# Product loads, slots and lists re-ordered at the two ends of the routed stage of a cross-attention and mixture-of-experts kernel

### What does this kernel compute?

```python
# 16 batches of 128 rows of 128; 8 heads of 64; 16 experts, hidden 256, top 3
x = x + xattn(layernorm(x), ctx)               # softmax(q k^T / 8) v Wo + bo
h = layernorm(x)
raw_gate = softmax(h @ gate)                   # 16 experts
mask = one_hot(top_k(raw_gate, 3)).sum()
g = mask * raw_gate; g = g / max(sum(|g|), 1e-12)
hidden = relu(einsum("btd,edh->bteh", h, W1) + b1)
expert_out = einsum("bteh,ehd->bted", hidden, W2) + b2
x = x + einsum("bte,bted->btd", g, expert_out)
```

### What does the change do?

Three things change. First, a product load of two batches waits for a number of scattered tiles instead of all 63. TensorE sums the counts after every second batch (they are kept in `earlier_even`), VectorE works from them, between tile steps, the last tile that can hold a row of the pair, and SyncE reads three limits for each pair of batches, for buffers 0 to 7, 8 to 14, and 15. A limit so moves in steps of 8, 7 and 1 tiles, and is never under 16 tiles. All eight loads are on SyncE's queue and all eight stores on ScalarE's. Second, `slots(11)` moves on VectorE from the first half of step 15 to the end of step 14, and `lists_of(11)` on GpSimd from step 15 to behind the steps, which is the same place in GpSimd's order but for the instructions around it. Third, `dests` of batches 13, 14 and 15 are issued further ahead of the lists that read them.

```diff
...
         e_inv = [sb(f"e_inv{p}", [P, 1]) for p in range(2)]
         chosen = [sb(f"chosen{p}", [P, TOP_K, E]) for p in range(2)]
         mask = [sb(f"mask{p}", [P, E], BF16) for p in range(2)]
-        earlier = [sb(f"earlier{p}", [P, E], BF16) for p in range(2)]
+        earlier_even = sb("earlier_even", [P, B // 2 + 1, E], BF16)
+        earlier_odd = sb("earlier_odd", [P, E], BF16)
+        most = sb("most", [P, NF], I32)
+        most_tiles = sb("most_tiles", [P, NF], I32)
+        most_f = sb("most_f", [P, NF])
+        within = sb("within", [P, NF, E])
+        within_rest = sb("within_rest", [P, NF, E])
+        last_tile = sb("last_tile", [P, NF])
+        limit_i = sb("limit_i", [P, NF, 4], I32)
+        limit_s = sb("limit_s", [P, NF, 4], I32)
+        limit = sb("limit", [P, NF, 4], I32)
         place = [sb(f"place{p}", [P, E]) for p in range(2)]
         placed = [sb(f"placed{p}", [P, TOP_K, E]) for p in range(2)]
         slot = [sb(f"slot{p}", [P, TOP_K], I32) for p in range(2)]
...
         fill_base_ready = sem("fill_base_ready")
         fill_at_ready = sem("fill_at_ready")
         hot_ready = sem("hot_ready")
+        limit_step = sem("limit_step")
         table_ready = sem("table_ready")
         t_full = sem("t_full")
         full_step = sem("full_step")
         full_hot_ready = sem("full_hot_ready")
         own_ready = sem("own_ready")
-        t_taken = sem("t_taken")
         taken_ready = sem("taken_ready")
         t_tab_a = sem("t_tab_a")
         table_a_ready = sem("table_a_ready")
...
         def is_tile(s):
             return 0 <= s < TILES
+        def earlier(b):
+
+            return earlier_odd[:, :] if b % 2 else earlier_even[:, b // 2, :]
+
         def landed(eng, b):
             if b >= ROWS:
...
         def fin(g):
             return slice(g * FIN, (g + 1) * FIN)
-        def load_products(eng, first):
-
-            for j in bufs:
-                eng.wait_ge(y_out[j], 16 * len(range(j, TILES, BUFS)))
-            for g in range(first, NF, 2):
-                eng.dma_start(prod_sb[:, fin(g), :, :],
-                              results[g * FIN * N * TOP_K:(g + 1) * FIN * N * TOP_K, :].rearrange(
-                                  "(b n k) d -> n b k d", b=FIN, k=TOP_K)).then_inc(y_in[g], 16)
+        def load_product(eng, g):
+            eng.dma_start(prod_sb[:, fin(g), :, :],
+                          results[g * FIN * N * TOP_K:(g + 1) * FIN * N * TOP_K, :].rearrange(
+                              "(b n k) d -> n b k d", b=FIN, k=TOP_K)).then_inc(y_in[g], 16)
         block = ctx.enter_context(nc.Block())
...
                 sp.wait_ge(xt_in[s % BUFS], 16 * (s // BUFS))
                 load_tile(s)
-            load_products(sp, 0)
+            sp.wait_ge(limit_step, 12)
             for g in range(NF):
-                sp.wait_ge(sum_ready, g + 1)
-                sp.dma_start(out_v[:, fin(g), :], x1[:, fin(g), :]).then_inc(out_done, 16)
+                low = sp.value_load(limit[0:1, g, 0:1], min_val=16, max_val=16 * 4)
+                high = sp.value_load(limit[0:1, g, 1:2], min_val=16, max_val=16 * 4)
+                last = sp.value_load(limit[0:1, g, 2:3], min_val=16, max_val=16 * 3)
+                for j in bufs:
+                    sp.wait_ge(y_out[j], low if j < BUFS // 2 else high if j < BUFS - 1 else last)
+                load_product(sp, g)
+            for j in bufs:
+                sp.wait_ge(y_out[j], 16 * len(range(j, TILES, BUFS)))
             sp.wait_ge(out_done, 16 * NF)
         @block.gpsimd
...
             nc.gpsimd.memset(before[:, :], 1.0).then_inc(cast_ready, 1)
             nc.gpsimd.memset(zero[:, :], 0.0).then_inc(zeroed, 1)
             nc.gpsimd.memset(ones[:, :], 1.0).then_inc(const_ready, 1)
-            nc.gpsimd.memset(earlier[0][:, :], 0.0).then_inc(const_ready, 1)
+            nc.gpsimd.memset(earlier_even[:, 0, :], 0.0).then_inc(const_ready, 1)
             nc.gpsimd.iota(expert_i[:, :], [[1, E]], base=0, channel_multiplier=0).then_inc(cast_ready, 1)
             def rstd1_of(g):
...
                                       dest_i[:, b:b + 1, :].rearrange("p a k -> p k a")).then_inc(dest_ready, 1)
             def step(i, p):
-                if live(i - 4):
+                if live(i - 4) and i < B - 1:
                     lists_of(i - 4)
                 if live(i - 1) and i < B - 1:
                     rstd_of(i - 1)
...
                 pool.indirect_dma_start(results, bass.IndirectOffsetOnAxis(ap=xt[s][:, DEST:DEST + 1].bitcast(I32), axis=0),
                                         yg[j][:, :], None).then_inc(y_out[j], 16)
+            lists_of(B - 5)
             dests(B - 4)
+            dests(B - 3)
             row_is_whole(B - 4)
             list_k(B - 4, 0)
             rstd_of(B - 2)
             list_k(B - 4, 1)
+            dests(B - 2)
             list_k(B - 4, 2)
-            dests(B - 3)
             row_is_whole(B - 3)
             list_k(B - 3, 0)
             rstd_of(B - 1)
             list_k(B - 3, 1)
             list_k(B - 3, 2)
-            dests(B - 2)
-            lists_of(B - 2)
+            row_is_whole(B - 2)
+            list_k(B - 2, 0)
             dests(B - 1)
+            list_k(B - 2, 1)
+            list_k(B - 2, 2)
             scatter(0)
             scatter(1)
             pool.wait_ge(fill_at_ready, 1)
...
             bring_rows(B - 1)
             for s in range(7, TILES + LAG2):
                 tile_step(s)
-            load_products(act, 1)
+            for g in range(NF):
+                act.wait_ge(sum_ready, g + 1)
+                act.dma_start(out_v[:, fin(g), :], x1[:, fin(g), :]).then_inc(out_done, 16)
         @block.vector
         def _(dve):
...
                     nc.vector.tensor_reduce(mask[p][:, :], chosen[p][:, :, :].rearrange("p k e -> p e k"), AX_X,
                                             ALU.add).then_inc(mask_done, 1)
                 dve.wait_ge(mask_done, b + 1)
-                nc.vector.tensor_tensor(earlier[1 - p][:, :], earlier[p][:, :], mask[p][:, :], ALU.add).then_inc(earlier_done, 1)
+                nc.vector.tensor_tensor(earlier(b + 1), earlier(b), mask[p][:, :], ALU.add).then_inc(earlier_done, 1)
             def landed_before(b):
...
                     whole_xn2(i - 2)
                 if is_step(i, SURE + 3):
                     full_before()
-                if live(i - 4):
+                if live(i - 4) and i < B - 1:
                     slots(i - 4)
                 if is_step(i, SURE + 3):
                     full_places()
...
                     count_full()
                 if live(i - 1):
                     first_residual(i - 1)
-                if is_step(i, B - 1):
+                if i >= B - 2:
                     slots(i - 3)
                 if live(i - 2):
                     top_values(i - 2)
...
             choose(B - 1)
             dve.wait_ge(earlier_done, B)
             nc.vector.tensor_copy(earlier_p[:, :, :],
-                                  earlier[B % 2][:, :, None].to_broadcast([P, E, P // PART])).then_inc(repeated, 1)
+                                  earlier(B)[:, :, None].to_broadcast([P, E, P // PART])).then_inc(repeated, 1)
             tile_step(6)
             dve.wait_ge(t_cnt, 1)
             dve.wait_ge(fill_base_ready, 1)
             places(B - 1, o_ps[:, E:2 * E])
             nc.vector.tensor_tensor(fill_at[:, :], o_ps[:, 3 * E:3 * E + 1], fill_base[:, :], ALU.add).then_inc(fill_at_ready, 1)
             nc.vector.tensor_scalar(filled[:, :], o_ps[:, 2 * E:3 * E], float(P - 1), None, ALU.add).then_inc(filled_done, 1)
+            with nc.allow_low_precision(reason="whole numbers below 2 ** 24"):
+                nc.vector.tensor_reduce(most[:, :], o_ps[:, 2 * P:2 * P + NF * E].rearrange("p (g e) -> p g e", g=NF), AX_X,
+                                        ALU.max).then_inc(limit_step, 1)
             slots(B - 1)
             dve.wait_ge(filled_done, 1)
...
             dve.wait_ge(t_tab, 1)
             nc.vector.tensor_copy(table[0:1, :, EARLY:TILES],
                                   o_ps[0:1, 0:2 * REST].rearrange("p (a t) -> p a t", a=2)).then_inc(table_ready, 1)
-            for s in range(11, EARLY):
-                tile_step(s)
+            tile_step(11)
+            dve.wait_ge(limit_step, 1)
+            nc.vector.tensor_scalar(most[:, :], most[:, :], float(P - 1), None, ALU.add).then_inc(limit_step, 1)
+            dve.wait_ge(limit_step, 2)
+            nc.vector.tensor_scalar(most_tiles[:, :], most[:, :], P.bit_length() - 1, None, ALU.arith_shift_right).then_inc(limit_step, 1)
+            tile_step(12)
+            dve.wait_ge(limit_step, 3)
+            nc.vector.tensor_copy(most_f[:, :], most_tiles[:, :]).then_inc(limit_step, 1)
+            dve.wait_ge(limit_step, 4)
+            nc.vector.tensor_tensor(within[:, :, :], most_f[:, :, None].to_broadcast([P, NF, E]),
```

(26 more changed lines are left out.)

### Where does the old version spend its time?

One profiled execution on the slowest core, in us unless ns is written; L12 is line 12 of the kernel. 1 busy time (PEld: TensorE's weight loads), 2 busy tenths in 40 slices (PEclk: granted clock), 3 DMA queues, 4 the chain that ended last, 5 costly groups with the idle time before them and its releaser, 6 DMA issues.

```text
span 251.4 us, 6047 instructions
## 1 busy us (share of the span) xinstructions
PE 209.2 (83%) x1777; PEld 178.7 (71%) x1777; DVE 176.1 (70%) x688; ACT 161.7 (64%) x608; POOL 140.0 (56%) x184
## 2 busy tenths in 40 slices
PE   7889889999999999999966879999999999930000
PEld 6658778888988888988755768899999989820000
DVE  3388899898888898888995677555565556520096
ACT  5388678988888988888862445666666666630000
POOL 5302251554557655557547577777777777777100
PEclk9999999999999999999997999999999999985555
DMA  6930995112332212510126115467471111111595
GB/s 192 238 90 16 354 325 134 48 47 79 85 87 84 60 40 82 161 34 33 34 66 159 36 53 210 113 156 183 121 180 63 55 53 52 55 52 52 152 377 159
DMA packets 31711, 28.73 MB, mean 114 GB/s; under 512 B 4176, under 2 KB 29136, under 8 KB 31296
## 3 DMA queue, kind: packets, MB, share of 16 engines
q1 hardware_dynamic: 24672, 17.06, 24.8%
q0 software_dynamic: 3696, 8.40, 9.5%
q10 hardware_dynamic: 3312, 2.90, 3.9%
HBM read 17.90 MB, written 10.44 MB: 113 GB/s over the span
## 4 chain that ended last, share of the span: by engine, by line
PE 60%; DVE 17%; DMA 6%; POOL 6%; issue 4%; ACT 4%; SPq 1%; POOLq 0%; DVEq 0%
PE s_ps L1166 6%; PE o_ps L1194 5%; PE s_ps L1214 5%; PE q_ps L1221 5%; PE o_ps L1214 5%; PE q_ps L1129 4%; PE k_ps L1221 4%; PE oT_ps L1177 4%; PE k_ps L1129 4%; DVE x L1112 4%; PE v_ps L1144 4%; ACT prob L616 3%; POOL results L565 3%; DVE smax L744 2%; PE v_ps L1230 2%
## 5 line engine op out<-in xcount | busy, mean ns | idle before, releaser
L524 POOL DMA_INDIRECT lists<-xrow,slot x48 | 55.1, 1148 | 41.4 <-DVE xrow L772 28.3
L565 POOL DMA_INDIRECT results<-yg,xt x63 | 60.4, 958 | 19.1 <-issue 13.7
L616 ACT ACTIVATE prob<-s_ps,nmax 128x128 f32<-128x128 f32 x128 | 45.3, 371 | 12.9 <-DVE nmax L748 12.9
L630 ACT ACTIVATE yg<-y_sb,xt 128x128 f32<-128x128 f32 x63 | 25.3, 402 | 28.5 <-DVE y_sb L806 28.1
L744 DVE TENSOR_REDUCE smax<-s_ps 128x4 f32<-128x512 f32 x32 | 22.0, 688 | 7.5 <-PE s_ps L1166 7.5
L616 ACT ACTIVATION_READ_ACCUMULATOR prob<-s_ps,nmax 128x1 f32 x128 | 26.8, 209 | 0.0
L1214 PE MATMUL s_ps<-w_sb,hidT 128*128 x144 | 22.6, 279 | 0.7 <-DVE y_sb L806 0.5
L1019 DVE TENSOR_TENSOR prob<-prob,rsum 128x512 f32<-128x512 f32 x32 | 22.1, 692 | 1.1
L1112 DVE TENSOR_TENSOR x<-x,prod_sb 128x256 f32<-128x256 f32 x24 | 9.6, 423 | 16.6 <-DMA prod_sb<-results 16.0
L1214 PEld LDWEIGHTS s_ps<-w_sb,hidT 128*128 128x128 f32 x144 | 19.0, 192 | 1.7 <-issue 1.3
L540 POOL TENSOR_TENSOR rstd<-ve,neg_half 128x1 f32<-128x1 f32 x16 | 9.5, 596 | 18.7 <-DVE ve L926 18.4
(11 more groups left out here) (175 smaller groups left out, 529.3 us busy)
## 6 DMA issues: line engine op xcount, KB each, us to landing
w_sb<-in_L_ffn_W SPq DMA_DIRECT2D x32, 128.0 KB, 2.5
xt<-lists SPq DMA_DIRECT2D x63, 65.0 KB, 2.0
b_sb<-in_L_ffn_b SPq DMA_DIRECT2D x1, 2048.0 KB, 9.5
prod_sb<-results SPq DMA_DIRECT2D x4, 384.0 KB, 6.6
prod_sb<-results ACTq DMA_DIRECT2D x4, 384.0 KB, 7.7
b_sb<-in_L_ffn_b SPq DMA_DIRECT2D x1, 1024.0 KB, 12.3
out<-x SPq DMA_DIRECT2D x8, 128.0 KB, 2.5
results<-yg,xt POOLq DMA_INDIRECT x63, 2.2
```

The lines of the kernel that those rows point to most:

```text
L524: pool.indirect_dma_start(lists, bass.IndirectOffsetOnAxis(ap=slot[b % 2][:, k:k + 1], axis=0), xrow[b % ROWS][:, k, :], None).then_inc(li ...
L565: pool.indirect_dma_start(results, bass.IndirectOffsetOnAxis(ap=xt[s][:, DEST:DEST + 1].bitcast(I32), axis=0), yg[j][:, :], None).then_inc ...
L616: last = nc.scalar.activation(prob[p][:, g, c, :], s_ps[g][:, c, :], ACT.Exp, bias=nmax[p][:, g, c:c + 1], scale=SCALE, accum_out=psum_row ...
L630: nc.scalar.activation(yg[k % BUFS][:, :], y_sb[k % 2][:, :], ACT.Copy, scale=xt[k][:, GATE:GATE + 1]).then_inc(yg_ready, 1)
```

### How fast was the old version?

| what | value |
|---|---|
| median of 3 runs | 251.26 us |
| the profiled execution's own time | 253.17 us |
| its span | 251.4 us |
| TensorE busy | 209.2 us (83%) |
| VectorE busy | 176.1 us (70%) |
| ScalarE busy | 161.7 us (64%) |
| GpSimd busy | 140.0 us (56%) |
| mean granted clock of TensorE | 0.939 |
| DMA traffic | 28.73 MB, mean 114 GB/s |

### What was predicted before the run?

GpSimd sets the pace at the end, with landing, products, additions and store in series behind it. Overlapped additions and loads end near 234 us, the 2.2 us store gives 236, DMA sharing adds 0.5: forecast 236.5 us, range 233.5 to 243.5.

### Faster or slower?

The edit saved 4.1% of the run time.

The changed kernel takes 241.66 us (median of 4 runs, 241.08 to 242.71) against 252.23 us before (4 runs, 250.8 to 253.39): a ratio of 0.9589, 95% interval 0.9549 to 0.963, or 10.6 us less by the medians and 10.4 by the ratio.

A forecast was written before the change was run, and what follows sets the result against it.

The forecast's parts named there:

- Additions run behind the last bias, beside the scatters.: Kernel's end: early pairs' additions run from 223.0 us while GpSimd scatters; eight of 1.27 us reach 233.2.
- 56 of 63 tiles suffice, so no pair waits for the last scatter.: Kernel's end: rows fill about 56 of 63 tiles; tile 55 is issued seven scatters before the last, at 223.7 us.
- The rival of a slower kernel: Last 61 scatters: product loads stretch 1.27 us to 1.6, adding 20 us, ending near 256; slower by over 1%: 0.02.
- Products 4.1 us behind the landing of tile 55: Last product loads: tile 55 landed about 226.8 us, products in VectorE's reach at 231, near 232 for the last pair.
- The front is worth 0.5 us.: Front: GpSimd's waits of 2.85 us for batch 11 and 0.28 for its own copy; 0.5 us counted for all.
- the wait of 2.36 us for batch 15's variance: Front: GpSimd waits again, 2.36 us, for batch 15's variance, so only 0.5 us is counted there.
- The store of the last pair ends the kernel, at 236 us.: Kernel's end: additions and loads end together at about 234 us; the 2.2 us store brings the end to 236.
- a case that did not come, over 56 tiles in use: Kernel's end: last two or three pairs wait for the last scatter; 234.9 plus 4.1, 2.5 and 2.2 gives 243.7 us.

The follow-up runs named there:

- both kernels with seven scatters fewer: Changed kernel without scatters of tiles 56 to 62: 238.21 us, ratio 0.9467; the same with 24 limits read ahead of all product loads: 236.3 us, ratio 0.9401.

### Why was the prediction right, and by how much its steps missed?

The main cause of the gain: product additions no longer wait for the last scatter. With the product loads and stores alone changed, and slots, lists and copies left in their old places, the kernel takes 244.17 us, a ratio of 0.9658 (0.9596 to 0.9719): by the ratios 8.6 us of the 10.4. With slots, lists and copies alone changed it takes 251.2 us, a ratio of 0.9937 (0.9897 to 0.9977), 1.6 us. The two add up within their intervals.

- **Additions run behind the last bias, beside the scatters.** The prediction let them start at 223.0 us. They started at 220.42, and six of eight pairs were added without a wait; VectorE's wait for products fell from 16.02 to 3.8 us. Right.
- **56 of 63 tiles suffice, so no pair waits for the last scatter.** Right: the last product load was issued at 229.27 us, before the last scatter (229.54) was.
- **The rival of a slower kernel, product loads that stretch GpSimd's 1.27 us per scatter to 1.6.** It did not come: the last 61 scatters stood 1.26 us apart after the change as before it, and the longest of all 63 took 1.11 us in place of 0.96.
- **Products 4.1 us behind the landing of tile 55, which the prediction put at 226.8 us, and so near 231 and 232 us.** The load itself was sized right (3.9 us), its issue was not. The last load went out at 229.27 and its products were there at 233.2: SyncE reads three limits and passes sixteen waits for every pair, and loads that could go together went 2.9 us apart. With the 24 limits read ahead the last load went out 3.3 us earlier, at 225.94 us, but took 5.76 us. The landing at 226.8 does not follow from the trace before, either: an issue at 223.7 and the 2.4 us that the last scatter took there give 226.1.
- **The front is worth 0.5 us.** Near right for the order, blind to TensorE's clock. With the front alone changed the kernel takes 1.6 us less, but only 0.5 to 0.9 us less where executions of like mean clock are compared (252.24 against 252.78 us, 250.17 against 251.08). The prediction took the wait of 2.36 us for batch 15's variance as a wall that the earlier lists would run into. The wall itself can move. The chain to that variance passes GpSimd (batch 14's scaling behind batch 12's list) and then TensorE, whose clock was at half for most of 135.5 to 139 us (granted 0.52) behind 2.0 us of idling. With that idle time filled by seven matmuls, and nothing else changed, the clock was 1.00 there and the kernel took 251.01 us, a ratio of 0.9954 (0.992 to 0.9989). The clock is not a fixed gift of the change. With the front alone changed it fell again (0.59), with nothing but the limits read ahead it was at half from 130 to 136 us in the same order of slots and lists, and the one execution of the changed kernel with a mean clock of 0.953 took 242.71 us where those at 0.962 to 0.966 took 241.08 to 241.7. In the two profiles the last scatter came 3.0 us earlier; about 1.5 us of that go with the clock, 0.8 with the order, and 0.7 were there ahead of all that was changed.
- **The store of the last pair ends the kernel, at 236 us.** This is the step that failed. The last store had landed at 236.4, nearly where the sum had it, and the span went on to 240.0. GpSimd's closing DRAIN ended it, 9.3 us behind its last indirect DMA. With the seven last scatters left out, whose tiles hold no rows, that DRAIN ended at 230.3, the span fell to 236.1 and the time to 238.21 us (251.34 for the kernel before, measured beside it), a ratio of 0.9467 (0.9404 to 0.9529) where the changed kernel has 0.9589 (0.9549 to 0.963). And with the limits read ahead but all scatters kept, the additions ended 1.5 us earlier and the time stayed (ratio 0.9593, 0.9527 to 0.9659). Before the change the same DRAIN ended at 242.7, hidden under additions that ran to 249.2.
- **Span and time.** The prediction built its sum on the span, and forecast a time with it; an execution takes 1.7 us more than its span. Together with the 3.6 us to the DRAIN's end it makes up the 5.2 us between 236.5 and 241.7.

So the main mechanism was right, and that the time lay in the range was in part luck. Two misses in the sum cancelled: additions that began 2.6 us earlier than it said, and loads that went out late. The end was a third miss, and what kept 241.7 us inside was the upper part of the range, which had been left for a case that did not come, over 56 tiles in use (243.7 us by its own sum). GpSimd's DRAIN is what bounds the kernel now. What it does in its 9 us was not tried; nor what a kernel would take that leaves the scatters of empty tiles out by their true number.

### What carries over to other kernels?

When a tail is overlapped, ask for each engine when it is really done, its closing instructions included, and not only for the chain that the profile follows: here a chain that stopped 5.5 us before the end of the span was the sign. Work that waits on numbers known at run time should have them in registers before the first of it can start: three reads ahead of each load held loads that were otherwise free 2.9 us apart. Executions of one kernel differ by TensorE's clock, here by 1.7 us between the two groups of the kernel before, so a change of a microsecond is judged from many executions of like clock, and not from two traces. And a wait for data at the end of a chain is not a wall against gains upstream: follow that chain back through the engines that the change touches.

### What did the runs show of the hardware?

GpSimd's closing DRAIN ended 9.2 us behind its last indirect DMA in the kernel before, 9.3 in the changed one, 9.2 with the limits read ahead, with the tail alone, with the front alone and with TensorE's gap filled, and 8.7 in both kernels with seven scatters fewer, whose last scatter took 1.10 and 1.02 us in place of 0.96. The scatters themselves land far sooner: the last before the change 2.24 us after its start. The Trainium skill, "Perfetto Trace Analysis", section "DMA Instruction — SWDGE (GPSIMD)", says that the profiled end of such an instruction is the end of writing descriptors and not of the movement; the traces agree (0.96 us for the record, landing 2.24 us after its start), but the 9 us of the DRAIN are longer than either.

A read of one 4-byte value into a register of SyncE took 0.27 to 0.29 us (medians of the three reads; the longest single one 0.53), and 0.15 more for the register operations behind it. The Trainium skill, "DMA: Bandwidth & Descriptors", section "Latency and other measured facts", puts the floor of such a load at about 600 ns; here the starts of two reads in a row are 0.6 us apart, with the register work and the check between them, and the load alone takes less than half. The measurement decides: a read here costs 0.3 us, and 0.6 with the work around it.

TensorE's granted clock fell to one half (1.2 GHz) behind 2.0 us of idling at about 134 us in the kernel before, and stayed at full (2.4 GHz) behind 1.16 us in the changed one. With the front alone changed it fell twice, the second time behind 1.24 us of idling, hardly more. With the limits read ahead, a change far behind this place, it was at half from 130 to 136 us (granted 0.50). The same instructions do not always get the same clock in this place.
